# Softmax denominators: one VectorE sum per 128 rows instead of ScalarE's eight accumulators

### What does this kernel compute?

```python
sim = jnp.einsum('bhid,bhjd->bhij', q * sc, k * sc)
sim = jnp.where(m[:, None, None, :], sim, -jnp.finfo(sim.dtype).max)
attn = jax.nn.softmax(sim, axis=-1)          # b=4, h=8, i=1024, j=78
out = jnp.einsum('bhij,bhjd->bhid', attn, v)
out = out.transpose(0, 2, 1, 3).reshape(b, n, h * dh)
return _ln(out @ Wo, out_gamma)
...
activated = jnp.tanh(attended) + text
moe_out = _moe(activated, probs, w_gate, w1, w2)
```

### What does the change do?

The exponentials no longer write row sums. VectorE sums the finished tile, all eight heads in one `tensor_reduce`, ahead of the reciprocal; `link` makes VectorE wait for the result before the operation that reads it.

```diff
                     for h in range(H):
                         head = score[par][u][:, h * NK:(h + 1) * NK]
-                        last = A_(head, head, ACT.Exp, bias=smax[par][u][:, h:h + 1], accum_out=ssum[u][:, h:h + 1])
+                        last = A_(head, head, ACT.Exp, bias=smax[par][u][:, h:h + 1])
                     last.then_inc(exp_ready, 1)
...
                 def sums(u):
                     v.wait_ge(exp_ready, 2 * s - 1 + u)
+                    link(ve.tensor_reduce(ssum[u][:], score[1 - par][u][:, 0:SK].rearrange("p (h n) -> p h n", n=NK), AX.X, ALU.add))
                     if s >= 2:
                         v.wait_ge(prob_ready, 2 * s - 3 + u)
                     ve.reciprocal(srec[u][:], ssum[u][:]).then_inc(rec_ready, 1)
```

### Where does the old version spend its time?

The page is one execution under the profiler, slowest core; times in us unless marked ns, Lnnn a source line. Parts: engine busy times, 40 slices in busy tenths (PEclk is TensorE's granted clock), DMA queues, the critical chain, the costliest instruction groups (busy, mean ns, idle before and its releaser), DMA issues.

```text
span 1374.7 us, 29104 instructions
## 1 busy us (share of the span) xinstructions
PE 1309.3 (95%) x10060; PEld 1264.2 (92%) x10060; DVE 899.8 (65%) x1744; ACT 851.6 (62%) x1892; POOL 558.6 (41%) x487
## 2 busy tenths in 40 slices
PE   7899998799999989999989999799999999999997
PEld 5777877799999989999988999799999999999997
DVE  3555775475555566877686633267788877777884
ACT  5778877334444334444454555388888888888884
POOL 2133467327763325354433077313333333333334
PEclk9999999999999999999988999899999999999999
DMA  9133243456666778786644146367777777777774
GB/s 313 58 123 131 96 139 118 148 156 164 183 174 179 209 220 233 206 224 162 184 162 138 55 165 210 126 208 235 241 231 222 227 223 232 241 241 232 233 225 86
DMA packets 140671, 252.65 MB, mean 184 GB/s; under 512 B 19024, under 2 KB 118592, under 8 KB 126272
## 3 DMA queue, kind: packets, MB, share of 16 engines
q1 hardware_dynamic: 107552, 202.11, 43.0%
q0 software_dynamic: 32608, 49.70, 17.2%
q10 hardware_dynamic: 448, 0.04, 0.0%
HBM read 165.70 MB, written 73.52 MB: 174 GB/s over the span
## 4 chain that ended last, share of the span: by engine, by line
PE 73%; ACT 11%; POOL 6%; DMA 3%; issue 3%; DVE 2%; SPq 1%; POOLq 0%; ACTq 0%; DVEq 0%
PE bank L716 63%; ACT area L949 6%; POOL xs L1754 5%; PE bank L675 3%; PE bank L620 3%; DMA text<-xs 2%; PE bank L757 1%; ACT area L942 1%; ACT text L922 1%; ACT z L929 1%; PE bank L566 1%; PE bank L610 1%; PE bank L664 1%; ACT tT L970 1%; PE bank L656 0%
## 5 line engine op out<-in xcount | busy, mean ns | idle before, releaser
L716 PE MATMUL bank<-x_h,w_h 128*128 128x256 f32 x1392 | 404.8, 291 | 1.6 <-DVE x_l L1318 1.0
L716 PE MATMUL bank<-x_h,w_l 128*128 128x256 f32 x1392 | 397.0, 285 | 0.0
L716 PE MATMUL bank<-x_l,w_h 128*128 128x256 f32 x1392 | 397.0, 285 | 0.0
L716 PE MATMUL bank<-w_h,h_h 128*128 128x256 f32 x1392 | 394.5, 283 | 0.0
L716 PE MATMUL bank<-w_l,h_h 128*128 128x256 f32 x1392 | 393.9, 283 | 0.0
L716 PE MATMUL bank<-w_h,h_l 128*128 128x256 f32 x1392 | 393.9, 283 | 0.0
L1313 DVE TENSOR_TENSOR w_l<-raw,w_h 128x1024 fp32r<-128x1024 f32 x224 | 267.4, 1249 | 19.6 <-ACT w_h L900 19.6
L716 PEld LDWEIGHTS bank<-x_h,w_h 128*128 128x128 f32 x1392 | 270.8, 195 | 2.0 <-DVE x_l L1318 1.2
L716 PEld LDWEIGHTS bank<-x_l,w_h 128*128 128x128 f32 x1392 | 270.7, 194 | 0.0
L716 PEld LDWEIGHTS bank<-x_h,w_l 128*128 128x128 f32 x1392 | 270.1, 194 | 0.0
L716 PEld LDWEIGHTS bank<-w_l,h_h 128*128 128x128 f32 x1392 | 267.2, 192 | 0.0
(11 more groups left out here) (226 smaller groups left out, 1726.9 us busy)
## 6 DMA issues: line engine op xcount, KB each, us to landing
raw<-in_W1b SPq DMA_DIRECT2D x39, 1024.0 KB
raw<-in_W2b SPq DMA_DIRECT2D x39, 1024.0 KB, 5.1
text<-xs SPq DMA_DIRECT2D x71, 256.0 KB
xs<-fill SPq DMA_DIRECT2D x26, 680.0 KB, 8.0
raw<-in_W1a SPq DMA_DIRECT2D x16, 1024.0 KB
raw<-in_W2a SPq DMA_DIRECT2D x16, 1024.0 KB, 6.0
b2b<-in_b SPq DMA_DIRECT2D x39, 128.0 KB, 4.5
X<-in_x SPq DMA_DIRECT2D x4, 1024.0 KB, 13.0
```

The costliest lines, as they stand in the source:

```text
L716: last = mm(dst, lhs(c, p), rhs(c, q), start=(c == 0 and n == 0), stop=(c == chunks - 1 and n == 2))
```

### How fast was the old version?

| | us |
|---|---|
| median of 3 runs (lowest to highest) | 1375.48 (1374.75 to 1376.64) |
| profiled execution, and its span | 1376.22, 1374.7 |
| TensorE busy over the span | 1309.3 (95%) |
| VectorE, ScalarE, GpSimd busy | 899.8, 851.6, 558.6 |
| from 83 to 134 us: TensorE, VectorE, ScalarE busy | 48.90, 28.74, 40.68 |
| idle of ScalarE, from 134 to 185 us, until TensorE's transposes of the probabilities (L664) | 10.2 in 4 waits |
| idle of VectorE there until the scores (L656) | 9.6 in 3 waits |
| share of the chain that ended last: the experts' products (L716), the exponentials (L949) | 63%, 6% |

### Faster or slower?

The kernel now needs 0.91% less time.

| | before | changed |
|---|---|---|
| median (lowest to highest), us | 1376.06 (1374.75 to 1377.68) | 1364.16 (1363.48 to 1365.19) |
| ratio, 95% interval | | 0.9909 [0.9896, 0.9922] |
| VectorE, ScalarE busy, us | 899.8, 851.6 | 920.7, 830.6 |

The account below looks back on a forecast made before the run. It took a ScalarE-TensorE loop to pace attention, with TensorE's idle time of about 15 us capping the gain. 0.56 us of most steps, about 1.5 us in two, and some first-stretch idle made about 10 us: 1365.5 us, range 1361 to 1371.

Parts of the forecast that it names:

- loop between ScalarE and TensorE: Attention steps: TensorE waits 0.56 us for ScalarE's copy of probabilities; without accumulator reads ScalarE gives back 1.6 us a step or more.
- TensorE's idle time caps the gain: Whole attention: ScalarE gives back 25 us over 16 steps, but TensorE's idle time of about 15 us caps the gain.
- 0.56 us, the idle time of the matmuls of the value product: Most attention steps: TensorE's wait for ScalarE's copy before the value product, 0.56 us, expected to be gained.
- the two steps of 13.15 us: Attention steps stretched to 13.15 us by a weight conversion of ScalarE: about 1.5 us expected to be gained there.
- the second sum: VectorE's second added reduction per step, 0.80 us like the maximum, said to fall into its wait for the next scores.
- The slower case: Added sum pushes VectorE's masking into GpSimd's multiplications; scores half a microsecond later than saved, 16 steps, about 1383 us; slower: chance 0.04.
- some of its 5 us of idle time: First stretch of the attention: TensorE is idle for 5 us, and some of that was expected to be gained.
- The experts moved forward: Experts behind the attention start on its last rows and should simply move forward; no size of their own given.

### Why was the prediction right, and where its terms were off?

- **The main cause: the accumulator reads stood on a loop between ScalarE and TensorE, and the attention's steps ran at the pace of that loop.** The forecast of 1365.5 us rested on this, and the kernel took 1364.16 us. Eight exponentials with their reads took 2.75 us, without them 2.0 us, so the copy of the probabilities behind them came early enough and TensorE's wait vanished: a steady step (two tiles) went from 12.20 to 11.38 us. With the reads put back beside VectorE's sums the step was 12.20 us again and the kernel took 1379.0 us, against 1376.3 us before the change. That shows that the reads, and not the new order of VectorE and GpSimd, carry the gain.
- **The forecast that TensorE's idle time caps the gain was right.** ScalarE gave back 1.5 us a step, 24 us over 16 steps, and 11.9 us came out of the time. TensorE is busy for 42.00 of 42.00 us from 84 to 126 us, against 39.90 us before. With the reads taken away from one tile of the two alone, the steady step was already 11.46 us; with half of TensorE's score products left out of the changed kernel it fell to 10.72 us, so nothing else held it at 11.38 us.
- **The forecast took 0.56 us, the idle time of the matmuls of the value product, from most steps: too small for the steady steps.** They gained 0.82 us. The weight load of that product had waited 0.80 us for the same copy, and about this came back: in the changed kernel the weight load runs beside the matmuls ahead of it, which a wait of the matmul alone doesn't count. Two steps with routing, the ninth and tenth, gained 0.09 us together, so there the term was too large.
- **The forecast took about 1.5 us from each of the two steps of 13.15 us: wrong.** Step 13 became longer, from 13.15 to 13.59 us, and step 14 shorter, from 13.15 to 12.14 us: 0.57 us together instead of 3 us. These steps hold the routing of a batch on VectorE, and I had looked only at ScalarE's conversion there. Without VectorE's sums they took 11.96 and 11.77 us, which is near the forecast. So what failed is the overlap: the second sum was said to fall into VectorE's wait for the scores. In a steady step it does, and leaving the sums out changed nothing (11.38 us); in the four routing steps VectorE's wait was used up, and the sums cost 2.8 us. The slower case had scores and exponentials come late because the masking met GpSimd's multiplications. They did come late in these steps, but the masking rows stayed at 0.49 to 0.55 us: the sums stood ahead of them.
- **The start was to give some of its 5 us of idle time: it gave 3.75 us up to the end of step 2**, in two profiles that begin alike. 2.06 us of it are less time ahead of the first value product. The other 1.69 us are a term that the forecast didn't have, TensorE's clock: with the reads that product came behind a wait of 2.40 us and took 4.11 us at a mean granted clock of 0.59, without them it came behind 1.66 us and took 2.43 us at 1.00.
- **That the total came within 1.4 us of the forecast is in part luck.** The routing steps, for which it took too much, and the steady steps and the start, for which it took too little, nearly cancel.
- **The experts moved forward, as forecast.** Their products read no changed tile; in the two profiles that begin alike, the transpose that waits longest for a load of their rows (5.9 us before, 4.1 us after) started at 270.85 us before and at 258.56 us after, 12.3 us earlier. The spans of these two differ by 10.6 us. The missing 1.7 us went to the clock: between 698 and 750 us two groups of 96 expert matmuls took 13.69 and 13.40 us in the changed kernel, against 12.62 and 12.80 us before, at mean granted clocks of 0.82 and 0.85 against 0.90 and 0.89. In the changed kernel's other profile they took 12.53 and 12.77 us, so this too belongs to the execution. The medians differ by 11.9 us.

### What carries over to other kernels?

Ask how long an engine's list is between two hand-overs to the engine that limits, and how much idle time that engine has: the first says whether a cheaper instruction moves anything, the second how much it can. Size a TensorE wait by the weight load's idle time or by the pitch of the step, not by the matmul's idle time alone. Before work is moved onto an engine with idle time on average, look for the few steps in which it has none; they decide what the move costs. Where a change shortens a wait of TensorE, read the granted clock behind that wait too, in more than one execution.

### What did the runs show of the hardware that I had not expected?

- An accumulator read costs ScalarE less than its row says: the row is 0.19 us long, but the pitch of a 128x78 exponential went from 0.344 us (2.75 us for eight) to 0.25 us, so one read cost 0.09 us.
- TensorE's granted clock in the first score products differs between executions of one kernel: a mean of 1.00 of the full 2.4 GHz between 23 and 30 us in one, 0.76 in the other, with 0.50, the 1.2 GHz level, from 24 to 27 us, behind the same wait of 0.69 us; the eight matmuls took 2.37 or 4.06 us. The Trainium skill, "TensorE: Matmul & The Clock Gate", Part 1, says that the number of slow matmuls at a kernel's start varies from run to run for the same kernel. These two profiles differ in the same way, though at 23 us and not at the first matmuls.
- A longer wait of TensorE can cost more than itself: in the kernel with half the scores the value product behind a wait of 2.56 us took 3.51 us instead of 2.40 us. The length of the wait alone doesn't tell. In that same kernel another one took 2.42 us behind a wait of 2.70 us, and in the changed kernel one took 4.08 us in the first profile and 2.40 us in the second, each behind 2.19 us.
- Routing operations of VectorE with two operands in SBUF grow when they meet GpSimd's multiplication: the one at 176.95 us took 1.87 us, though it takes 0.23 us in the profile without the sums, and it ends at 178.82 us, just behind GpSimd's multiplication (177.50 to 178.74 us). It starts 0.55 us ahead of that multiplication, while GpSimd issues an indirect transfer; what held it then isn't shown. Without the sums another one met the multiplication and took 1.52 us, up to 179.11 us, with the multiplication from 177.79 to 179.03 us. All 32 sums took 0.75 to 0.80 us, and no maximum took longer than 0.81 us, not even one that lay wholly beside a multiplication (133.44 to 134.24 us, GpSimd from 133.29 to 134.56 us in the changed kernel). The Trainium skill, "SBUF — State Buffer", section "Who interferes with whom", has it so: a VectorE instruction with two SBUF inputs contends with GpSimd's reads, a `tensor_reduce` never does on this chip; the traces agree with both. A `tensor_scalar` with one tensor operand grew as well, in the profile without the sums: from 0.17 to 1.13 us (181.17 to 182.30 us), with a multiplication of GpSimd from 181.00 to 182.27 us.
